# A chunked delta rule: the recurrence in chunks of 64 rows, with the second 32 rows of u and w corrected ahead of it

**Profiler page.** How to read it: one execution, slowest core, us unless ns; L and a number is a source line. 1 busy time by engine, 2 the same in 40 slices (tenths; PEclk the granted TensorE clock), 3 DMA queues, 4 the chain that set the end, 5 groups by cost and what they waited for, 6 DMA issues and landing times. The chain is left out here.

```text
span 526.1 us, 13212 instructions
## 1 busy us (share of the span) xinstructions
PE 417.8 (79%) x5049; PEld 330.8 (63%) x5049; DVE 303.7 (58%) x804; ACT 248.7 (47%) x528; POOL 142.2 (27%) x167
## 2 busy tenths in 40 slices
PE   2747999989966498889999988975999637329994
PEld 2646999655555476677887666662545526319994
DVE  5841555458862677677544565538178876714451
ACT  2505666466267378885422000055556426116653
POOL 4466455200036194000000000020023302713453
PEclk9999999967997589999968999996988655558999
DMA  8744533200000000000000000009100009444400
GB/s 262 207 132 118 141 102 78 82 0 1 1 1 1 4 4 6 4 5 4 1 2 1 1 1 0 2 21 214 28 0 1 0 14 330 137 125 125 118 30 1
DMA packets 27388, 30.31 MB, mean 58 GB/s; under 512 B 7670, under 2 KB 20899, under 8 KB 27328
## 3 DMA queue, kind: packets, MB, share of 16 engines
q1 hardware_dynamic: 22672, 22.04, 15.5%
q0 software_dynamic: 3008, 6.34, 3.6%
q10 hardware_dynamic: 1648, 1.10, 0.7%
HBM read 17.48 MB, written 9.49 MB: 51 GB/s over the span
## 5 line engine op out<-in xcount | busy, mean ns | idle before, releaser
L354 ACT ACTIVATE hT<-bank,w1s 128x128 f32<-128x128 f32 x184 | 52.5, 369 | 22.6 <-PE bank L282 22.4
L282 PE MATMUL bank<-xT,w1s 128*128 128x128 f32 x368 | 52.3, 288 | 0.6 <-ACT xT L346 0.6
L292 PE MATMUL bank<-W,hT 128*128 x368 | 50.2, 280 | 2.1 <-ACT hT L354 2.1
L282 PEld LDWEIGHTS bank<-xT,w1s 128*128 128x128 f32 x368 | 48.1, 204 | 1.1 <-ACT xT L346 1.0
L292 PEld LDWEIGHTS bank<-W,hT 128*128 128x128 f32 x368 | 45.9, 196 | 2.9 <-issue 2.7
L1147 DVE TENSOR_TENSOR d_BD<-bank,quarter 128x2048 f32<-128x2048 f32 x16 | 36.7, 2292 | 16.2 <-PE bank L847 16.2
L475 DVE COPY w1s<-W 128x516 f32 x46 | 20.0, 436 | 38.0 <-issue 25.6
L1051 ACT ACTIVATE d_BD<-d_TP 32x512 f32<-32x512 f32 x64 | 40.6, 635 | 0.9
L201 POOL DMA_INDIRECT xsort<-xr,pos x32 | 31.5, 985 | 32.2 <-DVE pos L424 21.9
L486 DVE SCALAR_TENSOR_TENSOR Y<-bank,xs 128x128 f32<-128x128 f32 x46 | 16.1, 350 | 30.1 <-PE bank L292 21.3
L1478 POOL TENSOR_TENSOR m_DSQ<-DEL 128x512 f32<-128x512 f32 x4 | 4.1, 1038 | 108.0 <-POOLq L854 105.3
(11 more groups left out here) (299 smaller groups left out, 969.5 us busy)
## 6 DMA issues: line engine op xcount, KB each, us to landing
xs<-xsort SPq DMA_DIRECT2D x46, 129.0 KB, 2.1
W<-in_L_ffn_w SPq DMA_DIRECT2D x2, 2048.0 KB
xsort<-pad SPq DMA_DIRECT2D x9, 129.0 KB
xsort<-pad ACTq DMA_DIRECT2D x8, 129.0 KB
xr<-in_L_attn_x SPq DMA_DIRECT2D x4, 256.0 KB, 5.9
xr<-xnext SPq DMA_DIRECT2D x4, 256.0 KB, 4.0
m_pairs<-FS SPq DMA_DIRECT2D x4, 256.0 KB
m_pairs<-firT SPq DMA_DIRECT2D x4, 256.0 KB
```

The source lines that it names most:

```text
L282: mm = pe.matmul(pH[t % 2][:, j * P:(j + 1) * P], w1s[:, t % NB, j * P:(j + 1) * P], xT[:, t, :], start=True, stop=True)
L292: mm = pe.matmul(pY[t % 2][:, 0:D], hT[:, t % 2, j, :], W2[:, bass.ds(e, 1), j, :], start=(j == 0), stop=(j == FC - 1))
L354: act.activation(hT[:, t % 2, j, :], pH[t % 2][:, j * P:(j + 1) * P], ACT.Gelu, bias=w1s[:, t % NB, F + j:F + j + 1]).then_inc(h_ready, 1)
```

**Timings so far.**

| what | value |
|---|---|
| time, median of 3 | 530.53 us (527.83 to 539.14) |
| profiled execution: its own time, its span | 527.83 us, 526.1 us |
| PE busy | 417.8 us (79%), 5049 instructions |
| DVE busy | 303.7 us (58%), 804 instructions |
| ACT busy | 248.7 us (47%), 528 instructions |
| POOL busy | 142.2 us (27%), 167 instructions |

**Task.**

```python
def _delta_rule(q, k, v, beta, chunk=32):
    ...
    A = -jnp.tril(jnp.einsum('bhncd,bhned->bhnce', kb, k), -1)
    T = solve_triangular(eye - A, jnp.broadcast_to(eye, A.shape), lower=True)
    u = T @ v
    w = T @ kb
    ...
    def step(S, inp):
        qi, ki, ui, wi = inp
        attn = jnp.tril(qi @ ki.transpose(0, 1, 3, 2))
        u_i = ui - wi @ S
        o_i = qi @ S + attn @ u_i
        return (S + ki.transpose(0, 1, 3, 2) @ u_i, o_i)
    S, o = jax.lax.scan(step, S0, (mov(q), mov(k), mov(u), mov(w)))
```

**Modification.** The recurrence goes over chunks of 64 rows, so 16 steps in place of 32, while the inverse stays at 32. For each group, `coupling` multiplies k by the second 32 columns of w in each 64, `mask_coupling` keeps the blocks that tie the second half of a chunk to its first, and `correct_u` and `correct_w` multiply them by the first halves of u and w and subtract from the second. For this w is turned to token order as well (`turn_w`, a copy by ACT). `scores` takes two heads at a time, alternating, in two banks; u is copied out of PSUM by ACT in place of DVE; the mask of M covers 64x64.

```diff
+    CS = 2 * C
+    STEPS_S = L // CS
...
+        WTOK = cst["firT"][:].rearrange("p c t -> p (c t)")[:, 0:2 * BANK].rearrange("p (s t c) -> p s t c", s=2, c=P)
+        GM = DEL[:].rearrange("p t c -> p (t c)").rearrange("p (s k o t q c) -> p s k o t q c", s=2, k=2, o=2, t=TB, c=C)
...
+        def tt_bank(i):
+            return banks[2 + i % 2] if i < STEPS else banks[2]
+        def tile_cols(tile):
+            return slice(tile * P, (tile + 1) * P)
+        def second_chunks(ap):
+            return ap.rearrange("p (q a c) -> p q a c", a=2, c=C)[:, :, 1, :]
...
-                def u0(g):
-                    pe.wait_ge(ut_ready, g + 1)
+                def scores(g, pair):
+                    if pair == 0 and g > 0:
+                        pe.wait_ge(gm_ready, 2 * g)
+                    if g > 0 or pair > 0:
+                        pe.wait_ge(m_ready, g * NH + pair * 2)
                     for t in range(TB):
-                        tr = pe.transpose(banks[g % 2][:, t * P:(t + 1) * P], UT[:, g % 2, t * P:(t + 1) * P], cst["ident"][:])
-                    tr.then_inc(u0_psum, 1)
-                def scores(g):
-                    for h in range(NH):
-                        n = g * NH + h
-                        rows = slice(h * DK, (h + 1) * DK)
-                        if n >= 2:
-                            pe.wait_ge(m_ready, n - 1)
+                        for k in range(2):
+                            h = 2 * pair + k
+                            rows, cols = slice(h * DK, (h + 1) * DK), tile_cols(g * TB + t)
+                            mm = pe.matmul(banks[4 + k][:, t * P:(t + 1) * P], KT[rows, cols], QT[rows, cols], start=True, stop=True)
+                    mm.then_inc(m_psum, 1)
+                def values(g):
+                    pe.wait_ge(bd_ready, STEPS + g + 1)
+                    if g > 0:
+                        pe.wait_ge(w0_taken, g)
+                    product(pe, banks[0], lambda t, a: VB[:, g * TB + t, a * DK:(a + 1) * DK], g % 2).then_inc(ut_psum, 1)
+                    if g > 0:
+                        pe.wait_ge(wt_ready, g)
+                    product(pe, banks[6], lambda t, a: KB[:, g * TB + t, a * DK:(a + 1) * DK], g % 2).then_inc(wt_psum, 1)
+                def turn_u(g):
+                    pe.wait_ge(ut_taken, g + 1)
+                    if g > 0:
+                        pe.wait_ge(u0_taken, g)
+                    for t in range(TB):
+                        tr = pe.transpose(banks[1][:, t * P:(t + 1) * P], UT[:, g % 2, t * P:(t + 1) * P], cst["ident"][:])
+                    tr.then_inc(uw_psum, 1)
+                def turn_w(g):
+                    pe.wait_ge(wt_ready, g + 1)
+                    for t in range(TB):
+                        tr = pe.transpose(banks[0][:, t * P:(t + 1) * P], WT[:, tile_cols(g * TB + t)], cst["ident"][:])
+                    tr.then_inc(uw_psum, 1)
+                def coupling(g):
+                    pe.wait_ge(m_ready, (g + 1) * NH)
+                    for pair in range(2):
                         for t in range(TB):
-                            cols = slice((g * TB + t) * P, (g * TB + t + 1) * P)
-                            mm = pe.matmul(banks[4 + n % 2][:, t * P:(t + 1) * P], KT[rows, cols], QT[rows, cols], start=True, stop=True)
-                        mm.then_inc(m_psum, 1)
+                            for k in range(2):
+                                h = 2 * pair + k
+                                rows = slice(h * DK, (h + 1) * DK)
+                                out = banks[4 + k][:, pair * 2 * P + t * CS:pair * 2 * P + (t + 1) * CS].rearrange("p (q c) -> p q c", c=C)
+                                mm = pe.matmul(out, KT[rows, tile_cols(g * TB + t)], second_chunks(WT[rows, tile_cols(g * TB + t)]),
+                                               start=True, stop=True)
+                        mm.then_inc(g_psum, 1)
+                        if pair == 0:
+                            pe.wait_ge(g_psum, 2 * g + 1)
+                def correct_u(g):
+                    pe.wait_ge(gm_ready, 2 * (g + 1))
+                    pe.wait_ge(u0_taken, g + 1)
+                    pe.wait_ge(corrected, 2 * g + 1)
+                    for t in range(TB):
+                        for h in range(NH):
+                            for q in range(2):
+                                first, then = slice(2 * q * C, (2 * q + 1) * C), slice((2 * q + 1) * C, (2 * q + 2) * C)
+                                cols = slice(h * DK, (h + 1) * DK)
+                                mm = pe.matmul(banks[7][then, t * P + h * DK:t * P + (h + 1) * DK], GM[first, g % 2, h % 2, h // 2, t, q, :],
+                                               U[first, g * TB + t, cols], start=True, stop=True)
+                    mm.then_inc(c_psum, 1)
+                def correct_w(g):
+                    pe.wait_ge(gm_ready, 2 * (g + 1))
+                    pe.wait_ge(w0_taken, g + 1)
+                    for t in range(TB):
+                        for h in range(NH):
+                            cols = slice(h * DK, (h + 1) * DK)
+                            mm = pe.matmul(banks[3][cols, t * CS:(t + 1) * CS].rearrange("p (q c) -> p q c", c=C), WTOK[:, g % 2, t, cols],
+                                           GM[:, g % 2, h % 2, h // 2, t, :, :], start=True, stop=True)
+                    mm.then_inc(c_psum, 1)
                 transposes(STEPS)
                 pe.wait_ge(t_ready, NG + STEPS)
                 pe.wait_ge(fir_taken, P // CB)
+                scores(0, 0)
                 for g in range(NG):
-                    i = STEPS + g
-                    scores(g)
+                    values(g)
                     if g + 1 < NG:
-                        transposes(i + 1)
-                    pe.wait_ge(bd_ready, i + 1)
-                    if g >= 1:
-                        pe.wait_ge(wt_ready, g)
-                        pe.wait_ge(ut_ready, g)
-                    if g >= 2:
-                        pe.wait_ge(u0_ready, g - 1)
-                    product(pe, banks[6], lambda t, a: VB[:, g * TB + t, a * DK:(a + 1) * DK], g % 2).then_inc(ut_psum, 1)
-                    product(pe, banks[7], lambda t, a: KB[:, g * TB + t, a * DK:(a + 1) * DK], g % 2).then_inc(wt_psum, 1)
+                        transposes(STEPS + g + 1)
                     if g > 0:
-                        u0(g - 1)
-                u0(NG - 1)
-                pe.wait_ge(u0_ready, NG)
-                pe.wait_ge(m_ready, NG * NH)
-                pe.wait_ge(wt_ready, NG)
-                pe.wait_ge(sb_zero, 1)
+                        scores(g, 0)
+                        correct_u(g - 1)
+                    turn_u(g)
+                    turn_w(g)
+                    scores(g, 1)
+                    if g > 0:
+                        correct_w(g - 1)
+                    coupling(g)
+                correct_u(NG - 1)
+                correct_w(NG - 1)
+                pe.wait_ge(corrected, 2 * NG + 1)
+                pe.wait_ge(cleared, 2)
                 def w_state(b, n):
-                    c, t = n % CT, n // CT
-                    cols = slice((b * TH + t) * P + c * C, (b * TH + t) * P + (c + 1) * C)
+                    c, t = n % 2, n // 2
...
-                    pe.matmul(banks[b][c * C:(c + 1) * C, 0:P], WT[:, cols], SB[:, b, :], start=True, stop=True).then_inc(ws_psum, 1)
+                    pe.matmul(banks[b][c * CS:(c + 1) * CS, 0:P], WT[:, cols], SB[:, b, :], start=True, stop=True).then_inc(ws_psum, 1)
...
-                for g in range(NG):
+                def spread(g):
                     i = STEPS + g
                     act.wait_ge(tt_psum, i + 1)
                     if g < 2:
@@ -1069,12 +1141,26 @@
                     else:
                         act.wait_ge(wt_psum, g - 1)
                     for a in range(CT):
-                        cp = act.activation(spread_dst(g % 2, a), blocks(banks[2 + i % 2][a * C:(a + 1) * C, :]), ACT.Copy)
+                        cp = act.activation(spread_dst(g % 2, a), blocks(banks[2][a * C:(a + 1) * C, :]), ACT.Copy)
                     cp.then_inc(bd_ready, 1)
+                spread(0)
+                for g in range(NG):
+                    act.wait_ge(ut_psum, g + 1)
+                    if g >= 2:
+                        act.wait_ge(uw_psum, 2 * (g - 2) + 1)
+                    act.activation(UT[:, g % 2, :], banks[0][:], ACT.Copy).then_inc(ut_taken, 1)
                     act.wait_ge(wt_psum, g + 1)
-                    act.activation(WT[:, g * BANK:(g + 1) * BANK], banks[7][:], ACT.Copy).then_inc(wt_ready, 1)
-                act.wait_ge(ut_psum, NG)
+                    act.activation(WT[:, g * BANK:(g + 1) * BANK], banks[6][:], ACT.Copy).then_inc(wt_ready, 1)
+                    if g + 1 < NG:
+                        spread(g + 1)
+                    act.wait_ge(uw_psum, 2 * g + 2)
+                    if g >= 2:
+                        act.wait_ge(c_psum, 2 * (g - 1))
```

(138 more changed lines are left out.)

**After the run.** The edit cost 1.1% of the run time.

| | before | after |
|---|---|---|
| median | 529.33 us (12 runs, 523.5 to 543.69) | 539.36 us (12 runs, 530.95 to 544.46) |
| ratio to before, 95% interval | | 1.0109 (1.0063 to 1.0156) |
| profiled execution: its own time, its span | 527.83 us, 526.1 us | 539.46 us, 537.7 us |
| stage ahead of the recurrence | 33.2 us | 56.2 us |
| recurrence, from its first matmul to the first of `intra` | 62.6 us in 32 steps | 54.4 us in 16 steps |

The kernel became slower by about 1% (ratio 1.0109, beyond its interval). The medians lie further apart, since the ratio leaves out executions more than 1.5% above the fastest of their kernel, seven of the twelve of after and its profiled one among them.

The account below looks back on a forecast made before the run. The prediction took the recurrence as bound by its ring between PE and DVE and the stage ahead by PE; -29 us and +22 us made -7 us, from about 529 us to 522 us, range 510 to 534 us.

Parts of the forecast that it names:

- the forecast gain: Recurrence: 16 steps of 64 rows in place of 32 give back about 29 us.
- a recurrence of 33 us, 29 us less than before: Recurrence: 16 steps make 30 us, plus about 3 us for reductions that stay, against 62.6 us before.
- a 64-row step at about 1.9 us: Recurrence: a step stays at about 1.9 us, as matmuls keep 128 moving columns and DVE operations their free size.
- The sum: Whole kernel: -29 us in the recurrence and +22 us in the stage ahead give -7 us.
- about 22 us of loss: Stage ahead: four groups add about 18 us, the last group's corrections standing alone another 3 to 4 us.
- The forecast for this: Stage ahead, per group at full clock: 4 to 5 us new PE work, less 1 to 2 overlap, plus 1 mask waits.
- The way to the other side: Stage ahead: low clock throughout, new matmuls taking turns, 17 us a group; kernel 540 us; slower by over 2%: chance 0.09.
- The exposed last corrections: End of the stage ahead: the last group's corrections stand alone before the recurrence and add 3 to 4 us.
- the 522 us forecast: Whole kernel: 522 us from about 529 us, range 510 to 534 us; chance of within 2% 0.54.
- the ring: Recurrence: four hops between PE and DVE that bound each step, 1.86 us a step before.

**Why the prediction was wrong.**

**The main cause.** The change came out slower (539.36 us against 529.33 us, ratio 1.0109) because the recurrence runs at half of TensorE's clock with the change, and at the full clock without it. 16 steps of 64 rows at half the clock take 54.4 us; 16 such steps at the full clock take 33.1 us, in three kernels: with a burst of dense matmuls put ahead of the recurrence, with the last group's coupling and corrections left out, and in the kernel before with its recurrence alone set to 64 rows. So 21.3 us of the forecast gain went to the clock. The clock falls ahead of the recurrence: in one profile of the changed kernel it is 1.00 from 262 to 292 us, 0.65 from 292 to 294 us and 0.50 from there, while PE makes the last group's corrections behind a wait of 1.39 us for the masks, and the recurrence begins at 296.00 us. In another it falls earlier, in the last group's `coupling` (a mean of 0.79 from 294 to 296 us, and 0.50 from there to the recurrence at 301.64 us). In all five profiles with the new stage every fall of the clock in that stage lies in a `coupling`, of any group, or within 2 us behind it. Behind the first three groups it comes back during the next group's products and what follows them; behind the last there are only waits and small matmuls.

**The step that failed: a recurrence of 33 us, 29 us less than before.** The prediction took a 64-row step at about 1.9 us because the matmuls and the operations on DVE (VectorE) keep their sizes. That is right at the full clock, where the step measured 1.89 us. The sum priced the stage ahead at both clocks and the recurrence at the full one alone: that clock, 1.00 from end to end in the recurrence of before, was carried over without a reason. It was the state in which PE happened to arrive, and narrowly so: in the profile of before the clock was 0.50 from 275 to 279 us and rose less than 1 us ahead of the recurrence. In the changed kernel PE arrives at half the clock. Its steps took 3.07 to 3.67 us, and the gain was 8.2 us in place of 29 us.

**In all eight profiles the recurrence kept the clock with which it began, in either shape.** The 32 steps of 32 rows, put behind the new stage, took 101.9 us at 0.50 (583.41 us for the kernel). The same 32 steps in the kernel before, held back by a pause of 14.84 us on PE, took 101.9 us at 0.50 as well (581.98 us). The 16 new steps behind the stage of before took 33.1 us at 1.00 (496.82 us). So the low clock follows the way PE arrives and not the new step. The Trainium skill, page "TensorE: Matmul & The Clock Gate", section "What's actually happening", says that the throttled state is the default and that activity releases it. The pause agrees with the first half: the clock went from 1.00 to a mean of 0.57 in it. With the second half the records agree only in part: PE stands as busy for 101.53 of 102 us behind the pause, and the clock stays at 0.50; dense matmuls of 128 rows by 128 weights did lift it, from 0.50 to 1.00 within 5.27 us.

**The stage ahead: its parts about right, its total only in the slower profile.** The prediction put about 22 us of loss there. It grew by 23.0 us in one profile of the changed kernel, of 539.46 us (33.2 to 56.2 us), and by 14.6 us in another, of 533.26 us (to 47.8 us); the difference between these two is again the clock. At the full clock a group took 10.5 us. Before it took 6.1 us, or about 6.7 us with the four transposes of u (0.6 us) that this first group did not have yet, so a group grew by about 3.8 us. The forecast for this was 4 to 5 us of work less 1 to 2 us of overlap plus 1 us of waits, so 3 to 5 us. Two heads' scores did overlap: eight score matmuls went from 1.71 to 1.16 us.

**The way to the other side was named half.** The prediction's rival was a clock that stays low through the longer stage, with the recurrence still at 33 us. The low clock did come, but what it cost most was the recurrence behind that stage. That this rival's 540 us lies by the measured 539.36 us is luck: it reckoned with a stage ahead of 73 us, where 56.2 us were measured, and with a recurrence of 33 us, where 54.4 us were. The exposed last corrections had been priced at 3 to 4 us; they took 4.9 us from the end of the last coupling to the recurrence (296.79 to 301.64 us), and the 21.3 us came behind them.

**What the change is worth without this.** With five dense matmuls, 5.27 us of PE time whose result is not read, ahead of the recurrence the changed kernel took 523.57 us, 0.9891 (0.9829 to 0.9953) of before. That it is close to the 522 us forecast, which had reckoned with the full clock in the recurrence, is luck in part: the burst's own time was in no term, and the stage ahead differs by several microseconds from one execution to the next. Still open is what in the last group's tail brings the clock down, the small matmuls of 32 rows or the waits between them; the two were not tried apart. A wait of 1.20 us ahead of the recurrence did not bring it down where the last group's coupling and corrections were left out. Why the recurrence keeps either clock is open as well.

**What to carry to other kernels.**

When a change puts a wait or many small matmuls just ahead of a long latency-bound chain on PE, price the chain at both clocks, and ask in which state PE will arrive there: a clock of 1.00 in the trace before is no promise. If the chain comes out at 0.50 from end to end, look at what PE did in the few microseconds ahead of it before looking at the chain, and try a short burst of dense matmuls there.

**What the runs showed of the hardware.**

- Both clock states held themselves in this loop. At 1.00 PE was busy for 30.57 of 33 us and kept the full clock; at 0.50 it was busy for 53.60 of 54 us and kept the half clock, in the same 16 steps. The same matmuls fill the time better when each takes longer, so a full PE row says little about the clock.
- A pause of 14.84 us on PE cost 54 us in a kernel that was otherwise unchanged (527.98 to 581.98 us): the pause itself, and 39.3 us more in the 32 steps behind it (62.6 to 101.9 us).
- One step of the ring at half the clock takes 3.07 us against 1.89 us, 1.6 times and not twice. The DVE half of the ring does not slow down with PE: `subtract` takes 285 ns at half the clock and 284 ns at the full one, and `state` 292 ns at both.
